# Macaron block on one core: expert numbers loaded by two, row moments taken by the first experts

**Profiler page.** One profiled execution on the slowest core, in us unless ns is written; L12 is line 12 of the kernel. 1 busy time (PEld: TensorE's weight loads), 2 busy tenths in 40 slices (PEclk: granted clock), 3 DMA queues, 4 the chain that ended last, 5 costly groups with the idle time before them and its releaser, 6 DMA issues.

```text
span 566.0 us, 14012 instructions
## 1 busy us (share of the span) xinstructions
PE 474.5 (84%) x3576; PEld 376.3 (66%) x3576; DVE 441.7 (78%) x1467; ACT 360.6 (64%) x1139; POOL 300.8 (53%) x306
## 2 busy tenths in 40 slices
PE   5599986499799955899999999889998658979994
PEld 4477664399699853465655666547766448979994
DVE  6989996338487874699999999889998435758786
ACT  5367756258587854777667776547775508668883
POOL 1413765704244453899888899423366551424444
PEclk9899999599989996999999999989999669989998
DMA  9800112553233015000000000000012155313301
GB/s 284 352 5 11 59 55 79 163 163 98 61 85 98 30 43 148 2 2 1 1 2 2 2 1 1 2 1 2 30 50 76 68 165 153 101 57 87 90 30 39
DMA packets 27037, 38.17 MB, mean 67 GB/s; under 512 B 4192, under 2 KB 22624, under 8 KB 26432
## 3 DMA queue, kind: packets, MB, share of 16 engines
q1 hardware_dynamic: 20560, 21.58, 12.8%
q0 software_dynamic: 5568, 13.64, 6.9%
q10 hardware_dynamic: 832, 2.05, 1.4%
HBM read 23.63 MB, written 16.69 MB: 71 GB/s over the span
## 4 chain that ended last, share of the span: by engine, by line
PE 45%; DVE 23%; issue 14%; ACT 9%; DMA 3%; POOL 2%; ACTq 2%; DVEq 2%; POOLq 0%; SPq 0%
PE e_h L928 9%; PE e_o L939 9%; DVE a_prod L427 5%; PE la_bank_qkv L1315 3%; PE la_bank_sumB L1306 2%; PE la_bank_sumA L1306 2%; PE la_bank_sumC L1306 2%; DVE la_prod L1104 2%; DVE e_hb L955 2%; DVE a_stats L492 2%; ACT a_n L614 2%; PE la_bank_cross L1342 2%; DVE a_ranked L520 2%; ACTq L122 2%; DVE a_weighted L475 1%
## 5 line engine op out<-in xcount | busy, mean ns | idle before, releaser
L405 POOL DMA_INDIRECT rows_sorted<-w_rows,a_where x64 | 61.9, 967 | 54.6 <-DVE a_where L555 39.6
L928 PE MATMUL e_h<-e_yT,e_w 128*128 128x128 f32 x624 | 85.3, 281 | 4.9 <-DVE e_hb L955 4.9
L939 PE MATMUL e_o<-w_w,e_hT 128*128 x624 | 84.9, 281 | 0.0
L928 PEld LDWEIGHTS e_h<-e_yT,e_w 128*128 128x128 f32 x624 | 77.9, 196 | 5.8 <-issue 5.8
L939 PEld LDWEIGHTS e_o<-w_w,e_hT 128*128 128x128 f32 x624 | 78.3, 197 | 0.0
L1189 POOL TENSOR_TENSOR la_kv<-la_relu,w_values 128x1152 f32<-128x1152 f32 x32 | 69.5, 2173 | 7.7 <-ACT la_relu L1258 7.7
L869 POOL DMA_INDIRECT out<-e_out,e_rows x39 | 37.4, 958 | 62.9 <-DVE e_out L991 59.6
L955 DVE TENSOR_TENSOR e_hb<-e_h,w_late 128x512 f32<-128x512 f32 x78 | 53.9, 691 | 21.6 <-PE e_h L928 21.4
L869 POOL DMA_INDIRECT rows_x<-e_out,e_rows x39 | 37.2, 954 | 62.0 <-DVE e_out L991 61.1
L885 ACT ACTIVATE e_w<-w_w 128x512 f32 x78 | 48.1, 616 | 13.9 <-issue 12.5
L896 ACT ACTIVATE e_hT<-e_hb 128x512 f32<-128x512 f32 x78 | 48.6, 623 | 5.3 <-DVE e_hb L955 3.0
(11 more groups left out here) (155 smaller groups left out, 1214.9 us busy)
## 6 DMA issues: line engine op xcount, KB each, us to landing
e_rows<-rows_sorted SPq DMA_DIRECT2D x78, 130.0 KB, 2.2
w_w<-in_w SPq DMA_DIRECT2D x2, 2048.0 KB, 12.8
w_rows<-in_x SPq DMA_DIRECT2D x8, 256.0 KB, 5.4
w_rows<-rows_x SPq DMA_DIRECT2D x7, 256.0 KB, 4.5
rows_sorted<-in_tails ACTq DMA_DIRECT2D x8, 130.0 KB, 3.8
rows_sorted<-in_tails SPq DMA_DIRECT2D x8, 130.0 KB, 4.2
rows_sorted<-w_rows,a_where POOLq DMA_INDIRECT x64
rows_sorted<-in_tails SPq DMA_DIRECT2D x1, 910.0 KB, 5.6
```

What stands on the lines that cost most here:

```text
L405: pool.indirect_dma_start(dram["sorted"], bass.IndirectOffsetOnAxis(ap=where[:, j * S + s:j * S + s + 1], axis=0), rows[:, s, j, :], None) ...
L928: last = pe.matmul(pH[u % 2][:, k * P:(k + 1) * P], w1[u % 2][:, k * P:(k + 1) * P], yT[u % 4][:, :], start=True, stop=True)
L939: last = pe.matmul(pO[u % 2][:, 0:D], hT[u % 2][:, k * P:(k + 1) * P], w["w2"][:, bass.ds(e * DF + k * D, D)], start=False, stop=(k == NC ...
```

**Timings so far.**

| | before |
|---|---|
| median of 3 runs | 568.19 us |
| the profiled execution | 567.83 us, span 566.0 us |
| TensorE matmul busy | 474.5 us (84%) |
| VectorE busy | 441.7 us (78%) |
| ScalarE busy | 360.6 us (64%) |
| GpSimd busy | 300.8 us (53%) |
| chain that ended last | PE 45%, DVE 23%, issue 14%, ACT 9%, DMA 3% |
| number loads on that chain | ACTq L122 2% |

**Computes.**

```python
x = x + 0.5 * ffn(layernorm(x))       # x: (4, 1024, 128), all in f32
x = x + linear_attention(layernorm(x))
x = x + 0.5 * ffn(layernorm(x))

# ffn: attention over the 4 sequences, 4 heads, then a mixture of 8 experts (D = 128, DF = 512)
y = layer_norm(x + mha(x), g1, be1)
idx = argmax(y @ Wg.T)                # one expert for each row
moe = relu(y @ W1[idx] + b1[idx]) @ W2[idx] + b2[idx]
z = layer_norm(y + moe, g2, be2)

# linear_attention: 16 heads of 8; q and k rotated, then relu
out = einsum(Q, cumsum(K outer v)) / (einsum(Q, cumsum(K)) + 1e-6)
out @ wo
```

**Modification.** Two things. First, `LOADED_AT_ONCE` goes from 16 to 2, and a load takes only numbers that were not loaded yet, and keeps the older ones in their registers. Second, the first experts phase takes mean and variance of each finished row (`bn_stats` and `bn_aggr` on VectorE, in a slot's own order of stages), writes them in two columns ahead of the row, and scatters 130 columns in place of 128. The linear attention loads 130 columns of each row, into the last two columns of the place of `z` and those of `x`, and its own two statistics stages are gone. In the second experts phase the two new stages issue nothing.

```diff
-LOADED_AT_ONCE = 16
+LOADED_AT_ONCE = 2
...
+        self.of_slot, self.loaded = {}, 0
...
-        lo, hi = max(i - max(self.lags), 0), min(i + n - min(self.lags), SLOTS)
+        lo, hi = self.loaded, min(i + n - min(self.lags), SLOTS)
...
-        self.of_slot = dict(zip(range(lo, hi), values))
+        self.of_slot = {t: self.of_slot[t] for t in range(max(i - max(self.lags), 0), lo)}
+        self.of_slot.update(zip(range(lo, hi), values))
+        self.loaded = hi
...
-        out = some(8, "out", [P, D])
+        FRONT = 2 if with_moments else 0
+        out = some(8, "out", [P, FRONT + D])
+        stats_out = sb("stats_out", [P, 6])
...
-                pool.wait_ge(*sem.at("out", t + 1))
+                pool.wait_ge(*sem.at("out" if with_moments else "made", t + 1))
...
+            def row_statistics(t, u, r):
+                if with_moments:
+                    dve.wait_ge(*sem.at("made", t + 1))
+                    dve.bn_stats(stats_out[:, :], out[u][:, FRONT:]).then_inc(sem["stats_out"], 1)
+
+            def row_moments(t, u, r):
+                if with_moments:
+                    dve.wait_ge(*sem.at("stats_out", t + 1))
+                    dve.bn_aggr(out[u][:, 0:FRONT], stats_out[:, :]).then_inc(sem["out"], 1)
+
+            unrolled(dve, [(centre, 5), (statistics, 4), (finish, 5), (aggregate, 4), (row_statistics, 5), (bias, 1), (row_moments, 5),
+                           (add, 3)], SLOTS, experts)
...
-                sp.dma_start(x[:, BATCH[g]:BATCH[g + 1], :],
+                sp.dma_start(loaded[:, BATCH[g]:BATCH[g + 1], :],
...
-            def statistics(t, u, r):
-                b, k = batch(t)
-                dve.wait_ge(*sem.at(f"x_loaded{b}", 16))
-                after(dve, sem, "moments", BATCH[b - 1] if b > 1 else 0)
-                dve.bn_stats(stats[b % 2][:, k * 6:(k + 1) * 6], x[:, t, :]).then_inc(sem["stats"], 1)
-
-            def aggregate(t, u, r):
-                b, k = batch(t)
-                dve.wait_ge(*sem.at("stats", t + 1))
...
-                means = moments[b % 2][:, :].rearrange("p (k two) -> p k two", two=2)[:, :, 0]
+                means = x_moments[:, BATCH[b]:t + 1, 0]
...
-                act.wait_ge(*sem.at("moments", t + 1))
+                act.wait_ge(*sem.at(f"x_loaded{b}", 16))
...
-        dram["x1"] = nc.dram_tensor("rows_x1", [N + SPARE, D], F32, kind="Internal").ap()
+        dram["x1"] = nc.dram_tensor("rows_x1", [N + SPARE, 2 + D], F32, kind="Internal").ap()
```

More of the change, by code:

```diff
@@ L817, in attention_phase, with experts_phase @@
                 "bases": bases, "slots": slots, "landed": landed, "means": means, "between": between, "again": lambda: sem.again(counts)}
-def experts_phase(nc, ctx, c, w, dram, dst, tag, earlier, bases, slots, landed):
+def experts_phase(nc, ctx, c, w, dram, dst, tag, earlier, bases, slots, landed, with_moments):
     ROWS_HELD = 16
@@ L833, in bank @@
             return banks.enter_context(nc.psum_tensor(f"{tag}_{name}", [P, 512], F32))
-        sem = earlier or Names(nc, "exp", f"loaded*{ROWS_HELD} w1 yT yT_sb h hb hT o a stats moments log rstd zg out "
+        sem = earlier or Names(nc, "exp", f"loaded*{ROWS_HELD} w1 yT yT_sb h hb hT o a stats moments log rstd zg made stats_out out "
                     "scattered*8")
@@ L904, in scale @@
                 act.wait_ge(*sem.at("log", t + 1))
-                after(act, sem, "out", t - 1)
+                after(act, sem, "made", t - 1)
                 act.activation(rstd[u % 2][:, :], log[:, :], ACT.Exp, scale=-0.5).then_inc(sem["rstd"], 1)
@@ L981, in centre @@
                 dve.wait_ge(*sem.at("moments", t + 1))
-                after(dve, sem, "out", t)
+                after(dve, sem, "made", t)
                 dve.scalar_tensor_tensor(zg[:, :], a[u % 2][:, :], moments[:, 0:1], w["g2h"][:, :],
@@ L990, in finish @@
                 after(dve, sem, f"scattered{u}", 16 * r)
-                dve.scalar_tensor_tensor(out[u][:, :], zg[:, :], rstd[u % 2][:, 0:1], rows[t % ROWS_HELD][:, D:2 * D],
-                                         ALU.mult, ALU.add).then_inc(sem["out"], 1)
-            unrolled(dve, [(centre, 5), (statistics, 4), (finish, 5), (aggregate, 4), (bias, 1), (add, 3)], SLOTS, experts)
+                dve.scalar_tensor_tensor(out[u][:, FRONT:], zg[:, :], rstd[u % 2][:, 0:1], rows[t % ROWS_HELD][:, D:2 * D],
+                                         ALU.mult, ALU.add).then_inc(sem["made"], 1)
+            def row_statistics(t, u, r):
[8 more added lines that the diff above has]
+                           (add, 3)], SLOTS, experts)
         counts = {name: SLOTS for name in sem.of}
@@ L1023, in bank @@
             return banks.enter_context(nc.psum_tensor(f"{tag}_bank_{name}", [P, 512], F32))
-        sem = Names(nc, tag, f"x_loaded*{BATCHES} stats moments log rstd nmr n nT nT_sb qkv qk_sb v_sb rc rs rot relu "
+        sem = Names(nc, tag, f"x_loaded*{BATCHES} log rstd nmr n nT nT_sb qkv qk_sb v_sb rc rs rot relu "
                     "kv cum*3 qT qT_sb state state_sb cross prod*3 sums num den inv o oT oT_sb proj out stats2 moments2 eps")
         x = w["rows"][:, :].rearrange("p (t c) -> p t c", c=ROW)[:, :, D:2 * D]
+        x_moments = w["rows"][:, :].rearrange("p (t c) -> p t c", c=ROW)[:, :, D - 2:D]
+        loaded = w["rows"][:, :].rearrange("p (t c) -> p t c", c=ROW)[:, :, D - 2:2 * D]
         n = some(2, "n", [P, D])
-        stats = some(2, "stats", [P, LOADED * 6])
-        moments, log = some(2, "moments", [P, LOADED * 2]), sb("log", [P, LOADED])
+        log = sb("log", [P, LOADED])
         rstd, nmr = some(2, "rstd", [P, LOADED]), some(2, "nmr", [P, LOADED])
@@ L1090, in scales @@
                 after(dve, sem, "n", BATCH[b - 1] if b > 1 else 0)
-                means = moments[b % 2][:, :].rearrange("p (k two) -> p k two", two=2)[:, :, 0]
-                dve.scalar_tensor_tensor(nmr[b % 2][:, 0:k + 1], means[:, 0:k + 1], -1.0, rstd[b % 2][:, 0:k + 1], ALU.mult,
+                means = x_moments[:, BATCH[b]:t + 1, 0]
+                dve.scalar_tensor_tensor(nmr[b % 2][:, 0:k + 1], means, -1.0, rstd[b % 2][:, 0:k + 1], ALU.mult,
                                          ALU.mult)\
@@ L1159, in vector @@
             straight([(aggregate2, 15), (invert, 12), (multiply(2), 11), (divide, 12), (total, 11), (statistics2, 14),
-                      (numerator, 11), (statistics, 0), (carry, 11), (multiply(0), 10), (multiply(1), 10), (aggregate, 0),
-                      (scales, 1)], NT, 8, [(scales, 0, 1)], between["vector"](dve))
+                      (numerator, 11), (carry, 11), (multiply(0), 10), (multiply(1), 10),
+                      (scales, 1)], NT, 8, (), between["vector"](dve))
         def gpsimd(pool):
@@ L1200, in logarithm @@
                 b, k = batch(t)
-                act.wait_ge(*sem.at("moments", t + 1))
+                act.wait_ge(*sem.at(f"x_loaded{b}", 16))
                 after(act, sem, "rstd", b)
-                act.activation(log[:, 0:k + 1], moments[b % 2][:, :].rearrange("p (k two) -> p k two", two=2)[:, 0:k + 1, 1],
+                act.activation(log[:, 0:k + 1], x_moments[:, BATCH[b]:t + 1, 1],
                                ACT.Ln, bias=w["eps"][:, :]).then_inc(sem["log"], 1)
@@ L1400, in macaron_kernel @@
             means_after.update({0: att1["means"](0), 1: att1["means"](1)})
-            exp1 = experts_phase(nc, held, c, w, dram, dram["x1"], "e1", None, att1["bases"], att1["slots"], att1["landed"])
+            exp1 = experts_phase(nc, held, c, w, dram, dram["x1"], "e1", None, att1["bases"], att1["slots"], att1["landed"], True)
         with ExitStack() as held:
@@ L1414, in macaron_kernel @@
             begun["values"].append((linear["sem"]["prod0"], NT))
-            exp2 = experts_phase(nc, held, c, w, dram, out, "e2", exp1["again"](), att2["bases"], att2["slots"], att2["landed"])
+            exp2 = experts_phase(nc, held, c, w, dram, out, "e2", exp1["again"](), att2["bases"], att2["slots"], att2["landed"], False)
         in_one_block(nc, [loaded, att1, exp1, linear, att2, exp2])
```

**Predicted.** It took TensorE to bound both experts phases (VectorE the first after the change) and VectorE the linear attention. 568.2 - 5 (second experts) + 0 (first experts) - 6 (linear attention) = 557 us, taken as 558, range 551 to 567 us.

**After the run.** Faster: a run takes 3.6% less time than it did.

The changed kernel takes 547.24 us (546.04 to 548.26, 4 runs) against 567.86 us for the kernel before on the same chip: a ratio of 0.9637, with a 95% interval of 0.9604 to 0.967. The profiled execution has a span of 546.4 us, where before had 566.0 us. The executions of the kernel before fall into two groups (of the 13 taken beside the first experiments six took 563.0 to 563.6 us and six 567.5 to 569.2), and its trace is of one in the upper group, at 567.83 us, which is 2.0 and 3.5 us above the medians that the experiments stand beside.

The account below looks back on a forecast made before the run.

Parts of the forecast that it names:

- the price of the long loads: Both experts phases: loads of 14 to 16 numbers take 2.0 to 3.6 us and lose 6 us a phase.
- the cost of the small ones: Both experts phases: loads of two take 0.45 to 0.6 us, mostly hide, and cost 1 us a phase.
- The new statistics in the first experts: First experts: VectorE comes to 2.05 to 2.17 us a slot, bounds the phase, loses 5 us; net 0 there.
- VectorE's busy time bounds it: Linear attention: bound by VectorE; without the statistics some 21 tiles lose 0.29 us each, 6 us.
- The strongest way to the other side: Both experts phases: 20 loads each cost about 0.5 us beyond savings, 20 us, giving 577 us; chance of slower 0.08.

**Why the prediction was wrong: the long loads cost about 10 us a phase, not 6.**

**The main cause.** The kernel before stopped in both experts phases because ScalarE and VectorE loaded the expert numbers of 16 steps in one piece. A load of 16 to 18 numbers takes 3.6 to 4.2 us, and the engine idles for 3.2 to 3.9 us of it. With the loads cut to two numbers and nothing else changed, the kernel took 548.93 us where the kernel before took 565.84 us: 16.9 us, against 20.6 us for the whole change. The two phases went from 84.65 and 85.93 us to 75.23 and 75.29 us, measured between the starts of the first and the last bias addition on VectorE, an instruction that comes once in each slot of 128 rows.

**The step that failed: the price of the long loads.** The prediction put 6 us a phase on them and kept 1 us as the cost of the small ones, so 5 us gained in each. The runs show 9.4 and 10.6 us gained in the traces, and 16.9 us in both together by the medians. Its 4 us for the first round of long loads came from one window of 15 us with 91 matmuls, judged by the rate of the next window (199 in 24 us, 8.3 a microsecond). That yardstick was disturbed too: its clock was 0.93, and it came right behind a stop. Undisturbed, the changed kernel makes 317 matmuls in 35 us, 9.06 a microsecond, which alone makes the loss 5.0 us. And the next window itself holds 199 matmuls where 24 us at that rate hold 217, so 2.0 us more of the loss lay inside the yardstick. The intervals of the bias addition in that round were 5.34, 1.88, 1.87 and 5.45 us, 14.5 us for four slots that need 8.0: 6.5 us lost; the round after it, 3.85, 1.87, 1.88 and 3.67 us, lost 3.3. That is 9.8 us, and the run with short loads gave back 9.4. Between single traces such lengths are good to 1 to 3 us: a phase whose instructions did not change took 83.34 us in one experiment where it took 84.65 before, and another 83.38 where it took 85.93.

**Why there were two stops a round.** ScalarE and VectorE reach their loads 7.5 to 10.4 us apart, since their stages have different lags, and each stop is paid nearly in full. With VectorE alone loading by two the phases took 79.58 and 80.76 us: half of the loss gone, ScalarE's breaks (5.36 and 3.86 us, 5.42 and 3.85 us) still there.

**The small loads hide where TensorE sets the pace.** The prediction kept 1 us a phase for them. In both phases of the kernel with short loads alone, and in the second experts of the changed kernel, nothing of it is seen: TensorE turned a slot every 2.0 us. In the first experts of the changed kernel, where VectorE sets the pace, it is seen. VectorE idled there 2.3 us in 12 times for its loads within 50 us, 0.19 us of each 0.53, and every second interval was about 0.1 us longer than the 2.07 us of the others, some 2 us over the phase. The Trainium skill, in Perfetto Trace Analysis, section Sequencer Loop, has engine instructions pushed into a queue where they wait, while a control instruction is run by the sequencer itself. By that rule a short load hides behind what is queued, and the trace before agrees: a load of 18 numbers took VectorE's sequencer 4.18 us, while the engine idled 3.65 us; the same load in the second experts took 4.08 us, with 3.92 idle.

```profile
L122 DVEq TENSOR_LOAD <-w_expert x6: 2214/2440/4181, 110.2 to 539.5; - x6
...
154.61 0.35 DVE L983 SCALAR_TENSOR_TENSOR e_zg<-e_a,e_moments,w_g2h 128x128 f32<-128x128 f32 x1 [3.65 <-issue]
```

In addition the rest of the ring can step every 1.88 us where TensorE needs 2.00, so what is not hidden is made up again. Loads of four (0.91 us on ScalarE, 0.97 on VectorE) were still almost free, with phases of 76.1 us; loads of eight (1.75 and 1.98 us, at the median) were not, with phases of 81.9 and 81.5 us.

**The new statistics in the first experts: right in what bounds the phase, and in size.** The prediction had VectorE's busy time pass TensorE's 2.0 us a slot and bound the phase, at 0.05 to 0.17 us a slot, 5 us in all. The same phase took 75.23 us with the short loads alone and 80.11 us with the statistics as well, so 4.9 us. VectorE was busy for 46.83 of 50 us (145 to 195 us) and waited for no other engine: its only waits are those for its own sequencer, while GpSimd and ScalarE wait for VectorE (engine and line <- what it waited for: us in total, times, longest).

```profile
POOL rows_x L875 <- DVE e_out L1008: 26.6, 23, 1.4
ACT e_hT L902 <- DVE e_hb L961: 8.5, 24, 0.5
DVE e_zg L989 <- issue: 2.3, 12, 0.3
PEld e_h L934 <- issue: 1.0, 4, 0.4
DVE e_moments L984 <- issue: 0.2, 1, 0.2
```

The undisturbed interval became 2.07 us instead of TensorE's 2.00, and every second one about 2.16, with the load. So some 2.7 us of the 4.9 are the statistics themselves and some 2 us are short loads that VectorE can no longer hide. Offset against the gain that had been sized too low, the phase came out 4.5 us shorter rather than unchanged.

**The linear attention: the size nearly right, the reason wrong.** The prediction said that VectorE's busy time bounds it and that, with the statistics of the rows gone, 0.29 us a tile would go, 6 us in all. It gained 7.0 us (132.6 to 125.6). But with all these statistics kept on VectorE, and only ScalarE's logarithm of a batch moved behind eight other stages, it took 126.6 us: 6.0 of the 7.0 us, and 558.52 us in total. The loss was a wait. Once in four tiles ScalarE, first thing in its step, stood for the last moments of the batch, which VectorE made almost last in its own; the denominator and the projection copy behind it came late, and two tiles took 4.98 and 4.52 us where the others took 4.0. A mean of 4.35 us a tile looked like a rate and was two long tiles in four. With the wait gone the tile takes 4.0 us with the statistics as it does without them; they fill VectorE, busy for 39.94 of 40 us, but they fit.

**The strongest way to the other side** was that the loads would not hide, for 577 us. Of it came the 2 us of the first experts alone.

**What stays open.** Whether the moved statistics gain anything once the loads are short: the ratios of the whole change (0.9604 to 0.967) and of short loads alone (0.9665 to 0.9779) touch, and their medians, 547.24 and 548.93 us, were taken beside different runs of the kernel before. By the intervals they lose 4.9 us and gain 7.0. Together with long loads they did gain, 560.42 against 565.84 us. The phases gain more in the traces than the medians do (20.1 against 16.9 us with short loads alone, 10.2 against 5.2 with VectorE alone by two); 2.0 and 3.5 us of that stand there because the traced execution of the kernel before was slower than the medians. Most of the rest was lost between the phases. The 2.7 us that the whole change lost between the stages is not explained either; the kernel with the short loads alone has 1.2 us of it.

**What to carry to other kernels.**

Loads of registers from SBUF are paid by the number and hide only up to what the engine has queued and the pipeline can make up: cut them small, spread them, and keep what is loaded, and do it on every engine, since stops of different engines at different times add up. Price a stall by the intervals of one instruction that comes once a step, from before the stall until the steady interval is back, and not by a count in a window whose yardstick may be disturbed itself. When a stage's mean is above its best step, look at the single intervals first: a pattern at the edge of a batch is a wait of some engine that runs in order, and moving the waiting stage down its order may bring what taking work away would bring.

**What the runs showed of the hardware that was not expected.**

While the phases run, a load on ScalarE and VectorE costs nearly in proportion, with little fixed part: on ScalarE 0.29 us for one number, at the median 0.49 for two, 0.91 for four, 1.75 for eight, and 3.6 us for 16, about 0.22 us each; on VectorE 0.53, 0.97 and 1.98 us for two, four and eight. TensorE's loads do not go in proportion: 0.54 us at the median for two numbers, 0.33 for four, 0.59 for eight, 1.1 for 16, but 1.33 for 11. Four cost it less than two. Its lines before, in the changed kernel and with loads of eight:

```profile
L122 PEldq TENSOR_LOAD <-w_expert x6: 848/1112/1331, 115.0 to 535.5; - x6
...
L124 PEldq TENSOR_LOAD <-w_expert x40: 308/536/727, 119.9 to 536.6; - x40
...
L124 PEldq TENSOR_LOAD <-w_expert x12: 337/592/779, 115.1 to 549.5; - x12
```

The Trainium skill, in Runtime: NRT & Kernel Launch, section Instruction fetch mechanics, gives some 200 ns a register for TENSOR_LOAD; the traces agree in size on ScalarE and VectorE, and not on TensorE, where 16 numbers in 1.1 us are 0.07 us each. The Trainium skill, in DMA: Bandwidth & Descriptors, section Latency and other measured facts, gives a `tensor_load` a floor of about 600 ns; here loads of two numbers took 0.49 us and a load of one 0.29 us, so the measurement decides.

Behind three of the four stops of 3 to 4 us in the kernel before, TensorE's granted clock was at the lower level (1.2 GHz) for 3 to 4 us; TensorE had idled for 2.20 us ahead of one, 2.00 us ahead of another, and 1.70 and 0.51 us ahead of the third. Behind the fourth, ScalarE's in the first experts, with 1.69 and 0.68 us idle, it stayed at 2.4 GHz. Repeated stops of under 2 us, with TensorE busy for 38.06 of 40 us, left it at 1.00.

```profile
148.00:149.00 1.00, 1.00 (x11) 1.00 (x11) 1.00 (x4) 0.90 (x4) 0.57 (x1) 1.00 0.20 66
157.00:158.00 1.00, 1.00 (x7) 1.00 (x7) 1.00 (x3) 1.00 (x3) 0.37 (x1) 0.50 0.19 66
499.00:500.00 1.00, 1.00 (x7) 1.00 (x7) 0.95 (x4) 0.90 (x4) 0.79 (x1) 0.50 0.00 0
490.00:512.00 22.00, 17.80 (x126) 17.24 (x126) 12.64 (x45) 12.66 (x36) 7.15 (x8) 0.84 0.25 70
```
